# Expert weights in a four-place ring: loads issued in two parts, ScalarE's copy halves in successive tiles

### Which function is being tuned?

```python
mod = (silu(c) @ wmod).reshape(2, 6, 1, 512)
sa, ca, ga, sb, cb, gb = (mod[:, n] for n in range(6))     # ga, gb kept at least 0.25 from zero
h = layernorm(x) * (1 + ca) + sa
q, k, v = elu(h @ Wq.T) + 1, elu(h @ Wk.T) + 1, h @ Wv.T   # 16 heads of 32
kv = einsum('bhtd,bhte->bhde', k, v)
z = 1 / (einsum('bhtd,bhd->bht', q, k.sum(axis=2)) + 1e-6)
x = x + ga * (einsum('bhtd,bhde,bht->bhte', q, kv, z) @ Wo.T)
h = layernorm(x) * (1 + cb) + sb
scores = sqrt(softplus(h @ router_w.T))
idx = top_k(scores + expert_bias, 4)
p = scores at idx, divided by their sum, zero elsewhere
for e in range(32):
    g, u = clip(h @ gate[e].T, -7, 7), clip(h @ up[e].T, -7, 7)
    acc += p[:, e] * ((silu(g) * u) @ down[e].T)
acc += the same with the shared expert's weights, unweighted
x = x + gb * acc
```

### What was edited?

The one landing semaphore of a place becomes two: one for gate and up, one for down. SyncE issues gate and up of expert e when expert e-4's last tile has left the first product (`gu_done`), then notes the arrival of expert e-1, and issues down when expert e-4's last tile has left the second product. Arrivals are counted twice per expert. ScalarE does the first copy half of an expert in the tile where its split begins, as before, once gate and up have landed; the second half, formerly at the end of that tile behind the write of y, is now done in the next tile, between `x_high` and the silu and ahead of a first half that this tile may have. VectorE's order is left as it was.

```diff
--- before.py
+++ after.py
@@ -229,7 +229,7 @@
         gathered = [sem(f"gathered{n}") for n in range(2)]
         stored = [sem(f"stored{n}") for n in range(2)]
         zeros_ready, zeros_stored = sem("zeros_ready"), sem("zeros_stored")
-        landed = [sem(f"landed{n}") for n in range(RING)]
+        in_landed, down_landed = ([sem(f"{n}_landed{s}") for s in range(RING)] for n in ("in", "down"))
         arrived, hi_ready, w_ready = sem("arrived"), sem("hi_ready"), sem("w_ready")
         xt_done, x_hi, xgT_ready = sem("xt_done"), sem("x_hi"), sem("xgT_ready")
         gu_done, guc_ready, sil_ready, act_ready = sem("gu_done"), sem("guc_ready"), sem("sil_ready"), sem("act_ready")
@@ -321,11 +321,14 @@
             for b in range(B):
                 sp.dma_start(modrow[:, b, :, :], mod_dram[:, b, :].partition_broadcast(P)).then_inc(modrow_loaded, 16)
 
-            def load_expert(e, s):
-                g, u, d = expert(s * EW)
-                sp.dma_start(g, gate[bass.ds(e, 1)].rearrange("e p c i -> p (e c) i")).then_inc(landed[s], 16)
-                sp.dma_start(u, up[bass.ds(e, 1)].rearrange("e p c i -> p (e c) i")).then_inc(landed[s], 16)
-                sp.dma_start(d, down[bass.ds(e, 1)].rearrange("e p c i -> p (e c) i")).then_inc(landed[s], 16)
+            def load_in(e, s):
+                g, u, _ = expert(s * EW)
+                sp.dma_start(g, gate[bass.ds(e, 1)].rearrange("e p c i -> p (e c) i")).then_inc(in_landed[s], 16)
+                sp.dma_start(u, up[bass.ds(e, 1)].rearrange("e p c i -> p (e c) i")).then_inc(in_landed[s], 16)
+
+            def load_down(e, s):
+                _, _, d = expert(s * EW)
+                sp.dma_start(d, down[bass.ds(e, 1)].rearrange("e p c i -> p (e c) i")).then_inc(down_landed[s], 16)
 
 
             sp.wait_ge(prod_done, number["q", NG - 1, GT - 1] + 1)
@@ -333,30 +336,40 @@
             sp.dma_start(su_w, sup).then_inc(shared_loaded, 16)
             sp.dma_start(sd_w, sdown).then_inc(shared_loaded, 16)
             for e in range(RING // 2):
-                load_expert(e, e)
+                load_in(e, e)
+                load_down(e, e)
 
             h2_v = h2_dram[:, 0:D].rearrange("(t p) d -> p t d", p=P)
             for g in range(NG):
                 if g == NG - 1:
                     sp.wait_ge(prod_done, number["wo", NT - 1] + 1)
                     for e in range(RING // 2, RING):
-                        load_expert(e, e)
+                        load_in(e, e)
+                        load_down(e, e)
                 sp.wait_ge(h2_ready, GT * (g + 1))
                 sp.dma_start(h2_v[:, GT * g:GT * (g + 1), :], xn).then_inc(h2_stored, 16)
 
 
-            def ring_step(i, s, load):
+            def note_arrival(i, s):
+                sp.wait_ge(in_landed[s], i * 32 + 32)
+                sp.sem_inc(arrived, 1)
+                sp.wait_ge(down_landed[s], i * 16 + 16)
+                sp.sem_inc(arrived, 1)
+
+            def ring_step(i, s, noted):
+
                 e = i * RING + s
-                if load:
-                    done = sp.value_load(tend_i[0:1, bass.ds(e - RING, 1)], min_val=1, max_val=MAXT)
-                    sp.wait_ge(y_done, done)
-                    load_expert(e, s)
-                sp.wait_ge(landed[s], (i + 1) * 48)
-                sp.sem_inc(arrived, 1)
+                done = sp.value_load(tend_i[0:1, bass.ds(e - RING, 1)], min_val=1, max_val=MAXT)
+                sp.wait_ge(gu_done, done)
+                load_in(e, s)
+                if noted is not None:
+                    note_arrival(noted, (s - 1) % RING)
+                sp.wait_ge(y_done, done)
+                load_down(e, s)
 
             sp.dma_start(acc_dram[0][TOK:TOK + P, :], xs[:, 0, :]).then_inc(sums_begun[0], 16)
             for s in range(RING):
-                ring_step(0, s, False)
+                note_arrival(0, s)
             acc_v = [a[0:TOK, :].rearrange("(t p) d -> p t d", p=P) for a in acc_dram]
             for t in range(NT):
                 if t == GT:
@@ -365,9 +378,12 @@
                 sp.wait_ge(sy_read, t + 1)
                 sp.dma_start(acc_v[0][:, t, :], srow[:, t % 2, :]).then_inc(sums_begun[t % 2], 16)
             sp.wait_ge(tables_ready, 1)
-            with sp.Fori(1, NE // RING) as i:
+            for s in range(RING):
+                ring_step(1, s, 1 if s else None)
+            with sp.Fori(2, NE // RING) as i:
                 for s in range(RING):
-                    ring_step(i, s, True)
+                    ring_step(i, s, i if s else i - 1)
+            note_arrival(NE // RING - 1, RING - 1)
 
 
             sp.wait_ge(all_stored, 1)
@@ -664,7 +680,7 @@
                     sc.wait_ge(probs_stored, 16)
                     sc.wait_ge(prod_done, number["SG", NG - 1, 2 * IC - 1] + 1)
                     for e in range(AHEAD):
-                        sc.wait_ge(arrived, e + 1)
+                        sc.wait_ge(arrived, 2 * e + 2)
                         for at, n in SPLIT:
                             split_hi(e, e * EW, at, n)
                 if kind == "out" and g < NG - 1:
@@ -692,27 +708,32 @@
                 sc.wait_ge(guc_ready, t + 1)
                 sc.activation(guc[:, par, 0:I], guc[:, par, 0:I], ACT.Silu).then_inc(sil_ready, 1)
 
-            def step(t, i, par, start):
+            def split_at(t):
+                return sc.value_load(etab[0:1, 1, bass.ds(t, 1)], min_val=0, max_val=NE - 1)
+
+            def step(t, i, par, start, before):
 
                 if start >= 1:
                     act_high(t - 1, 1 - par, first=(start < 3))
                 x_high(t + 1, 1 - par, first=(start == 0))
-                e = sc.value_load(etab[0:1, 1, bass.ds(t, 1)], min_val=0, max_val=NE - 1)
-                base = (e & (RING - 1)) * EW
-                with sc.If(e != 0):
-                    sc.wait_ge(arrived, e + 1)
-                    split_hi(e, base, *SPLIT[0])
+                e = split_at(t)
+                for begun, part_ in ((before, 1), (e, 0)):
+                    if begun is not None:
+                        with sc.If(begun != 0):
+                            sc.wait_ge(arrived, begun * 2 + (part_ + 1))
+                            split_hi(begun, (begun & (RING - 1)) * EW, *SPLIT[part_])
                 silu(t, par)
                 if start >= 1:
                     evac_y(t - 1, i - 1 + par, (t - 1) & 3, 1 - par, first=(start < 3))
-                with sc.If(e != 0):
-                    split_hi(e, base, *SPLIT[1])
-
+                return e
+
+            begun = None
             for t in range(4):
-                step(t, t // 2, t % 2, t)
+                begun = step(t, t // 2, t % 2, t, begun)
             with sc.Fori(2, pairs) as i:
+                begun = split_at(i * 2 - 1)
                 for par in range(2):
-                    step(i * 2 + par, i, par, 4)
+                    begun = step(i * 2 + par, i, par, 4, begun)
             act_high(pairs * 2 - 1, 1)
             evac_y(pairs * 2 - 1, pairs - 1, (pairs * 2 - 1) & 3, 1)
 
```

### What does the profiler show before the change?

One profiled execution on the slowest core, in us unless ns is written; L12 is line 12 of the kernel. 1 busy time (PEld: TensorE's weight loads), 2 busy tenths in 40 slices (PEclk: granted clock), 3 DMA queues, 4 the chain that ended last, 5 costly groups with the idle time before them and its releaser, 6 DMA issues.

```text
span 915.8 us, 15415 instructions
## 1 busy us (share of the span) xinstructions
PE 784.3 (86%) x3592; PEld 570.2 (62%) x3594; DVE 576.6 (63%) x1154; ACT 372.2 (41%) x641; POOL 306.4 (33%) x234
## 2 busy tenths in 40 slices
PE   3799999989985889888999986989999989999800
PEld 1677888878652434464877765767677767777700
DVE  3745553268686526676676666667776776767448
ACT  3432232221243441104556555556565656555400
POOL 1000000015745100001465553555655555556400
PEclk9899999999997899899999998999999999999965
DMA  9607300050115112101588887788898888877588
GB/s 343 257 1 267 79 1 1 0 207 1 47 47 186 56 46 58 46 25 58 95 233 214 202 242 228 190 219 184 227 239 182 225 237 193 219 175 171 94 248 324
DMA packets 55115, 138.88 MB, mean 152 GB/s; under 512 B 7536, under 2 KB 7664, under 8 KB 54576
## 3 DMA queue, kind: packets, MB, share of 16 engines
q1 hardware_dynamic: 37088, 94.99, 28.7%
q0 software_dynamic: 18000, 43.54, 25.6%
HBM read 99.72 MB, written 38.80 MB: 151 GB/s over the span
## 4 chain that ended last, share of the span: by engine, by line
PE 61%; DVE 14%; DMA 12%; issue 4%; ACT 3%; POOL 2%; DVEq 1%; SPq 1%; ACTq 0%; POOLq 0%
PE ps L732 14%; PE ps L734 13%; PE ps L733 13%; PE ps L747 6%; DMA w_big<-in_down_dram 5%; DMA work<-h_rows,stage 4%; PE ps L910 3%; PE ps L875 3%; PE ps L976 2%; PE ps L759 2%; PE ps L727 2%; DMA expert_sums<-scratch,stage 1%; DVE w_big L1389 1%; DMA w_big<-in_wmod_dram 1%; DVE w_qh L1473 1%
## 5 line engine op out<-in xcount | busy, mean ns | idle before, releaser
L479 POOL DMA_INDIRECT expert_sums<-scratch,stage x80 | 163.2, 2040 | 147.2 <-ACT scratch L689 136.9
L732 PE MATMUL ps<-hi_ring,xgT_hi 128*128 x320 | 137.0, 428 | 8.9 <-DVE w_big L1389 6.8
L459 POOL DMA_INDIRECT work<-h_rows,stage x81 | 81.2, 1003 | 148.6 <-DVE stage L1352 72.7
L734 PE MATMUL ps<-hi_ring,xgT_lo 128*128 x320 | 126.7, 396 | 0.0
L733 PE MATMUL ps<-w_big,xgT_hi 128*128 x320 | 126.3, 395 | 0.0
L1389 DVE TENSOR_TENSOR w_big<-w_big,hi_ring (+1 forms) x64 | 112.2, 1758 | 4.8 <-issue 4.8
L649 ACT ACTIVATE hi_ring<-w_big (+1 forms) x64 | 94.6, 1482 | 28.4 <-SPq L355 20.8
L693 ACT ACTIVATE work<-work 128x256 f32<-128x256 f32 x80 | 33.3, 416 | 122.7 <-DVE work L1427 122.7
L419 POOL TENSOR_TENSOR xs<-xs,scratch 128x512 f32<-128x512 f32 x12 | 15.7, 1314 | 198.4 <-DVEq L1241 198.4
L732 PEld LDWEIGHTS ps<-hi_ring,xgT_hi 128*128 128x128 f32 x320 | 60.7, 190 | 31.0 <-issue 21.5
L732 PE MATMUL ps<-hi_ring,actT_hi 128*128 x160 | 66.9, 418 | 4.5 <-DVE actT_lo L1435 2.8
(11 more groups left out here) (221 smaller groups left out, 1511.7 us busy)
## 6 DMA issues: line engine op xcount, KB each, us to landing
w_big<-in_gate_dram SPq DMA_DIRECT2D x32, 512.0 KB, 5.6
w_big<-in_up_dram SPq DMA_DIRECT2D x32, 512.0 KB, 6.7
w_big<-in_down_dram SPq DMA_DIRECT2D x32, 512.0 KB, 8.5
expert_sums<-scratch SPq DMA_DIRECT2D x1, 4352.0 KB, 17.1
xs<-in_x_dram SPq DMA_DIRECT2D x4, 1024.0 KB, 10.4
h_rows<-work SPq DMA_DIRECT2D x4, 1024.0 KB, 4.2
expert_sums<-scratch SPq DMA_DIRECT2D x16, 256.0 KB, 2.0
w_qh<-expert_sums SPq DMA_DIRECT2D x8, 512.0 KB, 9.9
```

Source lines behind the costliest of these rows:

```text
L459: pool.indirect_dma_start(out=xg[:, par, :], out_offset=None, in_=h2_dram, in_offset=bass.IndirectOffsetOnAxis(ap=stage[:, par, 0:1], axis ...
L479: pool.indirect_dma_start(out=acc_dram[par], out_offset=bass.IndirectOffsetOnAxis(ap=stage[:, par, 1:2], axis=0), in_=ye[:, par, :], in_of ...
L732: pe.matmul(out, hi, w_hi, start=first, stop=False)
L734: return pe.matmul(out, lo, w_hi, start=False, stop=last)
```

### What were the times without the change?

| what | before |
|---|---|
| median of three runs, us | 917.75 (917.35 to 920.68) |
| the profiled execution: time, us | 917.57 |
| its span, us | 915.8 |
| TensorE (PE) busy | 784.3 us, 86% |
| VectorE (DVE) busy | 576.6 us, 63% |
| ScalarE (ACT) busy | 372.2 us, 41% |
| granted TensorE clock, mean | 0.952 of full speed |
| DMA queue of the plain loads and stores | 94.99 MB, 28.7% of 16 engines' span |
| DMA queue of the indirect transfers | 43.54 MB, 25.6% of 16 engines' span |
| issue to landing of an expert's gate, up, down (medians), us | 5.6, 6.7, 8.5 |

### What happened to the run time?

Run time went down by 2.8%.

The changed kernel takes 893.69 us (median of 4 runs, 891.78 to 895.59) where the kernel before takes 919.21 us beside it: a ratio of 0.9721, 95% interval 0.9686 to 0.9756, or 25.6 us less by the ratio (25.5 between the medians).

A forecast was written before the change was run, and what follows sets the result against it. TensorE was taken to set the tiles' pace, held up most by waits for weights. 917.75 us less 15 (waits) and 9 (ScalarE's order), plus 4 (DMA), gave about 898 us, 886 to 912 in 8 of 10 cases.

The forecast's parts named there:

- What bounds the tiles: Expert tiles: TensorE sets the pace, held up most by the next expert's weights; ScalarE waited 20.8 us in nine places.
- ScalarE's order: ScalarE in the tiles: second copy half moved between x_high and the silu fits into idle time; 9 us counted of 14.
- seven tenths of a wait: Expert tiles: share of ScalarE's wait for weights reaching the end, from one wait of 3.75 us costing TensorE 2.68 us.
- The 15 us counted: Expert tiles: the part of ScalarE's 20.8 us of weight waits that reaches the end, nearly all expected back.
- Why the waits go: Weight loads: gate and up issued about 5 us earlier, first half not needing down (1.8 us later); longest wait 4.2 us.
- A tile with both halves: ScalarE in a tile that gets both copy halves: its silu is delayed by 1.5 us, so 9 of 14 us count.
- The charge for DMA, 4 us: DMA, already 0.82 busy in the slowest stretch: two experts' loads in flight make gathers of rows land later, 4 us added.
- The strongest way to be slower: Gathers become most tiles' wait, a quarter microsecond in each of 80 tiles, weights' wait only moved: 925 us; slower 0.08.

### Why was the prediction right?

The prediction gave 898 us, 886 to 912, and 893.69 us was measured. Its steps, one by one:

- **What bounds the tiles.** It said that ScalarE's waits for arrived weights (20.8 us in nine places) stand in front of the silu and so reach TensorE. That is the main cause of the outcome: with the changed loads alone, and ScalarE's order untouched, the kernel took 903.59 us beside 922.56 before, a ratio of 0.9812 or 17.3 us less (13 to 21 by the interval), and no such wait was left. It read from one tile that seven tenths of a wait reach the end; in the five tiles that held the waits of over 2 us, 16.8 us of them, 12.3 us went with the changed loads, 0.73. The 15 us counted lie inside the interval. But the 17.3 us are what is left after any cost of the loads to the gathers, and for both together the prediction had 15 - 4 = 11 us, which lies outside it.
- **Why the waits go.** It named both causes, gate and up issued about a tile (5 us) earlier and the first copy half no longer waiting for down. Gate went a median of 6.2 us ahead of down instead of 0.9, so 5.2 us earlier. For down it subtracted the medians of two loads, 8.5 and 6.7 us, though down is also issued about 0.5 us behind up (600.33 and 599.86), so it lands some 2.3 us behind it and not 1.8. Each cause was tried by itself, with ScalarE's halves in the new order: counting gate and up apart from down brought about 9 us on top of the order alone (906.01 us), issuing them early about 12 us on top of that (893.26 us). The third thing that the change does, that loads don't queue behind landings, brought nothing: the kernel of 893.26 us lacked it, every expert's loads being issued behind the last expert's landing.
- **ScalarE's order.** It counted 9 us for the half that moves into idle time, out of 14 for thirty gaps of 0.47 us of TensorE before the second product. The order alone gave 6.4 us (3 to 10 by the interval), and on top of the new loads it is 0.9721 against 0.9812, about 8 us. Among the tiles a clean pair of split tile and successor went from 10.19 to 9.88 us; in that pair the gap was not removed, 0.47 us before and 0.44 us after. Over all tiles about half of such gaps did go: with the new loads, TensorE's weight loads stood idle before the second product for 20.6 us with the old order of the halves and 11.6 us with the new one, and all their gaps before either product fell from 97 to 38. A gap counts for less than its length, though: the matmuls on both sides of the one of 0.47 us started 0.43 us apart (602.25 and 602.68) where 0.23 is usual, so it cost 0.20 us, and one of 0.34 us cost 0.09 (603.93 and 604.25). By these two costs, the 59 gaps that went are worth 5 to 12 us, an estimate. So the size came out near the 9 us, by more and cheaper gaps than it had counted.
- **A tile with both halves** was to delay its silu by 1.5 us. This happened in two tiles, by 1.60 and 1.56 us in VectorE's wait for the silu, and in one of them VectorE's two remainder halves then held TensorE for 4.09 us.
- **The charge for DMA, 4 us, was the mis-sized term.** The matmuls' waits for gathers went from 3.6 to 4.4 us, although the DMA engines' share rose from 0.82 to 0.87 in the slowest stretch. The gathers' median landing was 5.6 us before and 6.0 after, but it was 6.1 us too in the kernel that issued gate and up only with down, and 5.1 us in the one with every expert's loads behind the last landing, so the loads issued earlier are not shown to be the reason. In the chain of work that ended last the gathers went from 4% of the span to 6%, but with the changed loads alone it was 2%. So no cost of the size of 4 us is seen, though a small one isn't ruled out. Without the charge the same sum, taken from the 919.21 us measured beside the change, is 895.2 us. The strongest way to be slower, gathers that become the wait of most tiles, hung on the same term and didn't come: TensorE's matmuls waited for them in six places. (Its 925 us doesn't follow from its own terms: 20 us for 80 tiles, less the 9 of the order, make 917.75 us about 929.)

That the silu stood behind the late half is told by the trace of the kernel before: it started at 613.23 us, behind the half that began at 611.84, although VectorE's clip, its input, had ended at 609.62. The Trainium skill has it as a rule (TensorE: Matmul & The Clock Gate, the section "Architectural detail: the array is 16× 32×32, not 1× 128×128"): ScalarE and VectorE are strict FIFO. By that rule, the trace agrees, a wait put ahead of the silu is a wait of the silu.

On the loads and the gathers, which go through two queues, the Trainium skill (DMA: Bandwidth & Descriptors, "Queues, rings and completion order") says that a DMA engine takes turns between the queues it has work for, a packet at a time. The gathers' medians of 5.1 to 6.1 us in all the kernels do not contradict that; no run here shows the turns themselves.

What is still open in the tiles is the crowded place, where an expert of one tile makes two splits meet. After the change (span, busy us, granted clock, DMA share, GB/s):

```profile
546.04:556.92 10.88, 6.79 (x26) 5.25 (x27) 6.52 (x9) 4.81 (x7) 5.04 (x3) 0.84 1.01 344
```

and its timeline:

```profile
547.68 2.86 ACT L665 ACTIVATE hi_ring<-w_big  x2 [0.37 <-issue]
...
550.45 0.40 ACT L709 ACTIVATE work<-work 128x256 f32<-128x256 f32 x1
...
550.88 0.42 DVE L1452 TENSOR_TENSOR work<-work 128x256 f32<-128x256 f32 x1 [1.60 <-ACT work L709]
551.30 3.43 DVE L1410 TENSOR_TENSOR w_big<-w_big,hi_ring  x2
...
553.54 0.79 PE L753 MATMUL ps<-hi_ring,xgT_hi 128*128 x1 [4.09 <-DVE w_big L1410]
```

Here ScalarE's two halves stand ahead of the silu, VectorE's two ahead of the weights being ready, and the tile takes 10.88 us where a clean one takes 4.7. It took 12.88 us before, so even this one gained; but with the changed loads and ScalarE's old order it took 9.71 us, so in these traces, one of each, the new order cost about 1 us in this tile.

### What carries over to other kernels?

When an engine that works in order waits for a transfer ahead of a short step that another engine needs, price the wait by what stands behind it, not by that engine's busy share: ScalarE was 41% busy, and the changed loads that removed its 20.8 us of waits gained 17.3 us. Split a transfer's signal by what the first consumer reads, and issue each part when its own last reader is done; here these two brought about 9 and 12 us, with the copy halves in their new order. Letting transfers overlap each other's landings is a third thing, and it was worth nothing once the first two were there.

### What did the runs show of the hardware that was not expected?

The DMA engines carried more without making TensorE wait for it: 0.87 busy at 233 GB/s in the stretch that had 0.82 and 214 before, with 0.8 us more of waits of its matmuls for gathers in all. With every expert's loads behind the last landing they were 0.90 busy at 235 GB/s in that stretch, and these waits were 1.0 us.

A long wait of TensorE cost more than itself. With the order of the copy halves alone, TensorE stood 10.55 us in one tile, and the matmuls behind it ran at the lower level of the clock, 1.2 GHz: the granted clock of 563.60 to 567.46 us was 0.50. The same operations in its timeline before and after that wait:

```profile
550.65 0.39 PE L738 MATMUL ps<-w_big,xgT_hi 128*128 x1
...
564.19 0.63 PE L738 MATMUL ps<-w_big,xgT_hi 128*128 x1
564.62 0.63 PE L739 MATMUL ps<-hi_ring,xgT_lo 128*128 x1
...
567.94 0.39 PE L738 MATMUL ps<-w_big,xgT_hi 128*128 x1
568.17 0.39 PE L739 MATMUL ps<-hi_ring,xgT_lo 128*128 x1
```

At the lower level they start 0.43 us apart (564.62 - 564.19), at the upper 0.23 (568.17 - 567.94), and the mean granted clock of that tile was 0.73. The changed kernel has this too: behind the 4.09 us wait in its crowded tile the granted clock was 0.51 from 553.54 to 557.00 us.
